# A chunked GRU on eight cores: gate sums in PSUM banks of their own, and products in three sweeps

### What does this kernel compute?

```python
# x: (4, 512, 512); cond: (4, 512), the initial state; all float32
def cell(h, x):
    gi = x @ W_ih + b_ih
    gh = h @ W_hh + b_hh
    i_r, i_z, i_n = jnp.split(gi, 3, axis=-1)
    h_r, h_z, h_n = jnp.split(gh, 3, axis=-1)
    r = jax.nn.sigmoid(i_r + h_r)
    z = jax.nn.sigmoid(i_z + h_z)
    n = jnp.tanh(i_n + r * h_n)
    h_new = (1.0 - z) * n + z * h
    return (h_new, h_new)

def linear_bit(x, w, g):   # activations to 8 bits by row, weights ternary
    return jnp.einsum('bsd,od->bso', act_quant(rmsnorm(x, g)), ternary_quant(w))

hs = scan of cell over the 512 places of each of the 4 rows
h = silu(linear_bit(hs, w1, g1)) * linear_bit(hs, w2, g2)   # hidden 2048
out = x + linear_bit(h, w3, g3)
```

### What was edited?

The eight PSUM banks become one tensor. Banks 0 to 5 hold the sums: of each gate (candidate from h, reset, update) a bank for even and one for odd steps, with four places of 128 columns in each. The 16 products of 384 columns of a step become three sweeps of 16 products of 128 columns, in the order reset, candidate, update, each with a semaphore; the products by the low weights and the `by_c` products are cut likewise. ScalarE opens reset and update in two activations of 128 columns, and reads the scale from a register. The candidate keeps the scale C: the part from x is multiplied by C on GpSimd once per place, and tanh takes the scale, so VectorE's product of sum and reset is a plain one; the state's scale goes into `1 - update`, so that product is plain too. Stored sums are taken out two steps later and not one. The x sums of the later places share one bank, and the transposed rows share that bank too. Some waits change their order.

```diff
-        bank = [ctx.enter_context(nc.psum_tensor(f"bank{i}", [P, OW], F32)) for i in range(8)]
-        sum_bank, x_bank, h_bank, shift_bank = bank[0:3], bank[3:5], bank[5:7], bank[7]
+        psum = ctx.enter_context(nc.psum_tensor("banks", [P, 8 * OW], F32))
+        bank = [psum[:, i * OW:(i + 1) * OW] for i in range(8)]
+        x_bank, rows_bank, shift_bank = bank[6], bank[6], bank[7]
+        of_gates = psum[:, 0:6 * OW].rearrange("p (b g n) -> p b g n", g=3, b=2)
+        HN, RESET, UPDATE = range(3)
...
+        def all_sums(t):
+
+            first = t // 2 % 4 * P
+            return of_gates[:, t % 2, :, first:first + P]
+
+        def sums(t, gate):
+
+            return all_sums(t)[:, gate, :]
...
+            def scale_x(first, places):
+
+                pool.wait_ge(x_sb, first + len(places))
+                pool.tensor_scalar(gates[:, places[0]:places[-1] + 1, quarter(3)],
+                                   gates[:, places[0]:places[-1] + 1, quarter(3)], C, None, ALU.mult)\
+                    .then_inc(xn_scaled, 1)
...
-                pool.wait_ge(opened_done, t + 1)
+                pool.wait_ge(update_done, t + 1)
...
-                    at_least(pe, gates_kept, c.stored(min(t - RING, LAST - 1)))
+                        pe.wait_ge(x_sb, BLIND + 3 if t == BLIND else max(t + 1, AHEAD))
+                    at_least(pe, gates_kept, c.stored(min(t - 4, LAST - 1)))
                 else:
-                    at_least(pe, gates_kept, c.stored(t - RING))
+                    at_least(pe, gates_kept, c.stored(t - 2))
                 s = place(t) if c is main_count else t
-                for m in range(KC):
-                    pe.matmul(sum_bank[t % RING][tile(m), 0:G3], by_c[:, tile(m)], gates[:, s, 0:G3], start=True,
-                              stop=False, skip_group_check=True)
-
-            def products(t, state, w):
+                for gate in (RESET, HN, UPDATE):
+                    for m in range(KC):
+                        pe.matmul(sums(t, gate)[tile(m), :], by_c[:, tile(m)], gates[:, s, quarter(gate)], start=True,
+                                  stop=False, skip_group_check=True)
+
+            def products(t, state, w, gate):
 
                 for k in range(KC):
                     for j in range(KC):
-                        last = pe.matmul(sum_bank[t % RING][tile(j), 0:G3], state[:, tile(k)], w[:, k, j, :],
+                        last = pe.matmul(sums(t, gate)[tile(j), :], state[:, tile(k)], w[:, k, j, quarter(gate)],
                                          start=False, stop=False, skip_group_check=True)
                 return last
...
-                    products(t, change_hi[:, t % RING, :], whh_hi).then_inc(sums_ps, 1)
+                    products(t, change_hi[:, t % RING, :], whh_hi, RESET).then_inc(reset_ps, 1)
+                    products(t, change_hi[:, t % RING, :], whh_hi, HN).then_inc(hn_ps, 1)
+                    products(t, change_hi[:, t % RING, :], whh_hi, UPDATE).then_inc(update_ps, 1)
...
-                    products(t - 1, change_hi[:, (t - 1) % RING, :], whh_lo).then_inc(rest_ps, 1)
+                    at_least(pe, gates_kept, main_count.stored(t - 3))
+                    products(t - 1, change_hi[:, (t - 1) % RING, :], whh_lo, RESET)
+                    products(t - 1, change_hi[:, (t - 1) % RING, :], whh_lo, HN)
+                    products(t - 1, change_hi[:, (t - 1) % RING, :], whh_lo, UPDATE).then_inc(rest_ps, 1)
...
-                    sums, scale = gates[:, s, :], 1.0
+                    for gate, row, done in ((RESET, reset, reset_done), (UPDATE, update, update_done)):
+                        act.activation(row, gates[:, s, quarter(gate)], ACT.Sigmoid).then_inc(done, 1)
+                    scale = 1.0
                 else:
-                    act.wait_ge(sums_ps, c.inputs(t))
-                    sums, scale = sum_bank[t % RING], INV_C
-                act.activation(opened[:, :], sums[:, P:G3], ACT.Sigmoid, scale=scale).then_inc(opened_done, 1)
+                    act.wait_ge(reset_ps, c.inputs(t))
+                    act.activation(reset, sums(t, RESET), ACT.Sigmoid, scale=inv_c).then_inc(reset_done, 1)
+                    act.wait_ge(update_ps, c.inputs(t))
+                    act.activation(update, sums(t, UPDATE), ACT.Sigmoid, scale=inv_c).then_inc(update_done, 1)
+                    scale = inv_c
                 act.wait_ge(inner_done, t + 1)
-                act.activation(inner[:, :], inner[:, :], ACT.Tanh).then_inc(cand_done, 1)
+                act.activation(inner[:, :], inner[:, :], ACT.Tanh, scale=scale).then_inc(cand_done, 1)
...
+                dve.wait_ge(reset_done, t + 1)
                 if mode == "blind":
                     dve.tensor_tensor(inner[:, :], reset, bias[:, quarter(0)], ALU.mult).then_inc(inner_a, 1)
                 else:
-                    dve.scalar_tensor_tensor(out=inner[:, :], in0=sum_bank[t % RING][:, quarter(0)], scalar=INV_C,
-                                             in1=reset, op0=ALU.mult, op1=ALU.mult).then_inc(inner_a, 1)
+                    dve.wait_ge(hn_ps, c.inputs(t))
+                    dve.tensor_tensor(inner[:, :], sums(t, HN), reset, ALU.mult).then_inc(inner_a, 1)
                 dve.wait_ge(inner_a, t + 1)
+                if BLIND <= t < STEPS and mode != "full":
+                    dve.wait_ge(xn_scaled, max(t - AHEAD + 1, 0) + 1)
                 dve.tensor_tensor(inner[:, :], inner[:, :], gates[:, s, quarter(3)], ALU.add).then_inc(inner_done, 1)
 
             def share_of_new(t):
 
-                dve.tensor_scalar(keep_new[:, :], update, -1.0, 1.0, ALU.mult, ALU.add).then_inc(keep_done, 1)
+                dve.wait_ge(update_done, t + 1)
+                dve.tensor_scalar(keep_new[:, :], update, NEG_H, H_SCALE, ALU.mult, ALU.add).then_inc(keep_done, 1)
+                dve.wait_ge(cand_done, t + 1)
                 dve.wait_ge(keep_done, t + 1)
                 if t <= BLIND:
                     at_least(dve, h_full, t - 1)
-                dve.wait_ge(cand_done, t + 1)
-                dve.scalar_tensor_tensor(out=share_new[:, t % 2, :], in0=inner[:, :], scalar=H_SCALE, in1=keep_new[:, :],
-                                         op0=ALU.mult, op1=ALU.mult).then_inc(new_done, 1)
+                dve.tensor_tensor(share_new[:, t % 2, :], inner[:, :], keep_new[:, :], ALU.mult).then_inc(new_done, 1)
...
-                if BASE < t and stored(kind(t - 1)):
-                    keep_gates(t - 1)
+                if BASE + 1 < t and stored(kind(t - 2)):
+                    keep_gates(t - 2)
```

More of the change, by code:

```diff
@@ L127, in gru_ffn_program @@
         unsettled_count = sb("unsettled_count", [1, 1], I32)
-        W_SCALE, H_SCALE, C, INV_C, INV_H = (sc[:, i:i + 1] for i in range(5))
+        W_SCALE, H_SCALE, C, INV_C, INV_H, NEG_H = (sc[:, i:i + 1] for i in range(6))
         H_MAX = sc[:, 7:8]
@@ L193, in gru_ffn_program @@
                              "wtanh_done", "wq_done"))
-        STEP_NAMES = ("sums_ps", "turned_ps", "opened_done", "cand_done", "inner_a", "inner_done",
+        STEP_NAMES = ("reset_ps", "hn_ps", "update_ps", "turned_ps", "reset_done", "update_done", "cand_done", "inner_a", "inner_done",
                       "keep_done", "new_done", "flat_done", "change_done", "change_a", "low_done", "old_done",
@@ L199, in gru_ffn_program @@
         STEP_SEMS = [sem(n) for n in STEP_NAMES]
-        (sums_ps, turned_ps, opened_done, cand_done, inner_a, inner_done, keep_done, new_done, flat_done,
+        (reset_ps, hn_ps, update_ps, turned_ps, reset_done, update_done, cand_done, inner_a, inner_done, keep_done, new_done, flat_done,
          change_done, change_a, low_done, old_done, less_done, h_full, base_kept, gates_kept, hist_done, shift_ps,
          start_done) = STEP_SEMS
-        rest_ps, table_set = (sem(n) for n in ("rest_ps", "table_set"))
+        rest_ps, table_set, xn_scaled = (sem(n) for n in ("rest_ps", "table_set", "xn_scaled"))
         settled_sb, all_settled, count_sb, pass_ended, pe_go, act_go, pool_go, hist_ready = (
@@ L248, in x_home @@
         def x_home(i):
-            first = (x_bank[0], x_bank[1], h_bank[0], h_bank[1], sum_bank[2], sum_bank[0], sum_bank[1])
-            return first[i] if i < len(first) else x_bank[i % 2]
+            return bank[i % 7] if i < AHEAD else x_bank
         def x_before(i):
-            return i - 1 if i > TOGETHER + 3 else (i % 2 + 1 if i > TOGETHER + 1 else 0)
+            return i if i > AHEAD else (7 if i == AHEAD else (i - 6 if i > 6 else 0))
         def x_part(t, late_part):
@@ L284, in tanh_pieces @@
             return pieces([t0 + 1 for t0 in MEAN], t)
-        TOK_BANK, XQ_BANK, HIDDEN_BANK, DOWN_BANK = (3, 0), (4, 1), (2, 3), (0, 1)
+        TOK_BANK, XQ_BANK, HIDDEN_BANK, DOWN_BANK = (7, 0), (7, 1), (2, 3), (0, 1)
         LAST_N = NBLK * NOC - 1
@@ L334, in _, with less_base @@
                 .then_inc(hn_sb, 1)
+            def scale_x(first, places):
```

(65 more changed lines are left out.)

### Where does the old version spend its time?

The page is one execution under the profiler, slowest core; times in us unless marked ns, Lnnn a source line. Parts: engine busy times, 40 slices in busy tenths (PEclk is TensorE's granted clock), DMA queues, the critical chain, the costliest instruction groups (busy, mean ns, idle before and its releaser), DMA issues.

```text
span 291.6 us, 6681 instructions; the slowest of 8 cores (288.8 to 291.6 us)
## 1 busy us (share of the span) xinstructions
PE 192.5 (66%) x2546; PEld 83.7 (29%) x2546; DVE 186.0 (64%) x564; ACT 139.6 (48%) x334; POOL 110.5 (38%) x235
## 2 busy tenths in 40 slices
PE   0399879998865555655665555644675536788592
PEld 0144334343332222322322222212222213334241
DVE  0013778876667777666577777655656867488961
ACT  2005541443535555645535556555346553666930
POOL 0020303332333333345455555344578723357400
PEclk9999999999999999999999999999559695799688
DMA  6999996000000433300003453500000000000001
GB/s 118 334 321 336 335 215 176 2 3 3 0 2 0 147 146 144 142 7 0 4 2 97 138 147 102 172 0 2 1 0 3 1 0 0 2 0 0 0 37 44
DMA packets 6580, 23.23 MB, mean 80 GB/s; under 512 B 512, under 2 KB 904, under 8 KB 5392
## 3 DMA queue, kind: packets, MB, share of 16 engines
q1 hardware_dynamic: 6080, 22.55, 25.0%
q10 hardware_dynamic: 464, 0.22, 0.3%
HBM read 22.24 MB, written 0.52 MB: 78 GB/s over the span
## 4 chain that ended last, share of the span: by engine, by line
DVE 37%; PE 29%; ACT 16%; issue 7%; POOL 4%; DMA 4%; DVEq 1%; SPq 0%; POOLq 0%; ACTq 0%
PE bank L534 14%; PE bank L502 8%; ACT opened L724 7%; DVE inner L900 6%; DVE share_new L912 6%; DVE inner L903 6%; ACT inner L726 5%; DVE change_hi L932 5%; DVE change_flat L928 5%; DMA stage<-w_ih 4%; PE bank L601 3%; DVE whh_lo L975 2%; DVE late L1048 1%; DVE gates L891 1%; PE bank L527 1%
## 5 line engine op out<-in xcount | busy, mean ns | idle before, releaser
L534 PE MATMUL bank<-whh_hi,change_hi 128*32 128x384 f16 x848 | 48.0, 350 | 69.5 <-DVE change_hi L932 69.5
L502 PE MATMUL bank<-stage 128*32 128x384 f32 x512 | 47.6, 505 | 12.3 <-DMA stage<-w_ih 12.3
L724 ACT ACTIVATE opened<-bank,sc 128x256 f32<-128x256 f32 x53 | 25.1, 474 | 59.5 <-PE bank L534 59.5
L340 POOL TENSOR_TENSOR share_old<-opened,hcur 128x128 f32<-128x128 f32 x52 | 25.5, 490 | 73.4 <-ACT opened L724 73.4
L534 PEld LDWEIGHTS bank<-whh_hi,change_hi 128*32 128x32 f16 x848 | 19.0, 99 | 104.5 <-DVE change_hi L932 96.0
L527 PE MATMUL bank<-gates,by_c 128*32 128x384 f32 x424 | 47.7, 529 | 1.6 <-DVE sc L1193 1.6
L355 POOL TENSOR_TENSOR hcur<-share_new,share_old 128x128 f32<-128x128 f32 x56 | 30.1, 538 | 43.3 <-DVE share_new L912 43.3
L726 ACT ACTIVATE inner<-inner 128x128 f32<-128x128 f32 x56 | 17.4, 311 | 45.7 <-DVE inner L903 45.7
L900 DVE SCALAR_TENSOR_TENSOR inner<-bank,sc,opened 128x128 f32<-128x128 f32 x53 | 18.5, 350 | 31.0 <-ACT opened L724 30.8
L840 ACT ACTIVATE raw<-raw,at 128x512 f32<-128x512 f32 x48 | 31.7, 707 | 0.0
L912 DVE SCALAR_TENSOR_TENSOR share_new<-inner,sc,keep_new 128x128 f32<-128x128 f32 x56 | 19.7, 353 | 17.2 <-ACT inner L726 17.1
(11 more groups left out here) (144 smaller groups left out, 237.0 us busy)
## 6 DMA issues: line engine op xcount, KB each, us to landing
raw<-w SPq DMA_DIRECT2D x12, 1024.0 KB, 6.8
stage<-w_ih SPq DMA_DIRECT2D x4, 768.0 KB, 14.6
stage<-w_hh SPq DMA_DIRECT2D x3, 768.0 KB, 19.5
stage<-x_t SPq DMA_DIRECT2D x1, 1024.0 KB, 8.8
gains<-g SPq DMA_DIRECT2D x1, 1024.0 KB, 29.0
stage<-w_hh SPq DMA_DIRECT2D x2, 384.0 KB, 21.8
gains<-g SPq DMA_DIRECT2D x2, 256.0 KB, 28.7
stage<-x_res SPq DMA_DIRECT2D x1, 512.0 KB, 8.2
```

What stands on the lines that cost most here:

```text
L502: return pe.matmul(x_home(i)[tile(j), P:], xT[:, k, tile(place(i))], wih[:, k, j, :], start=(k == 0), stop=(k == KC - 1), skip_group_check ...
L534: last = pe.matmul(sum_bank[t % RING][tile(j), 0:G3], state[:, tile(k)], w[:, k, j, :], start=False, stop=False, skip_group_check=True)
L724: act.activation(opened[:, :], sums[:, P:G3], ACT.Sigmoid, scale=scale).then_inc(opened_done, 1)
```

### What were the times without the change?

| what | value |
|---|---|
| times of three executions | 293.0, 305.88, 307.22 us; median 305.88 us |
| the profiled execution, slowest core | span 291.6 us |
| the other cores of it | 288.8 to 291.2 us |
| PE busy | 192.5 us (66%) |
| DVE busy | 186.0 us (64%) |
| ACT busy | 139.6 us (48%) |
| POOL busy | 110.5 us (38%) |
| chain that ended last | DVE 37%, PE 29%, ACT 16%, issue 7%, POOL 4%, DMA 4% |
| PE in 188 to 206 us | granted clock 0.95 |
| PE in 206 to 250 us | granted clock 0.71 |

### What was expected?

A chain across four engines, not one engine's work, was taken to bound most of the 56 steps; 19.5 us gained less 2, some 17 us, gave 276 us from 293.0, and 278 us was expected given the spread, between 266 and 292.

### Faster or slower?

Run time went up by 3.0%.

The changed kernel took 301.86 us (301.16 to 302.69), where I had forecast 278 with 292 as the upper end. The ratio to the kernel before is 1.0305, with a 95% interval of 1.0278 to 1.0332: 3% slower. Some executions of the kernels here are slowed by a lower clock on some of its cores, so all ratios compare executions without that alone, in which the kernel before takes 293 us (its median over all four is 299.5 us).

A forecast was written before the change was run, and what follows sets the result against it.

The forecast's parts named there:

- Three sweeps end about when the wide products did: TensorE's products in a recurrent step: sweeps end after about 0.4, 0.65 and 0.9 us; the wide products take 0.83 us.
- the reset third is ready early: Reset sigmoid starts after a third of the products, takes about 0.31 us, ends near 0.8 us instead of 1.35.
- The slower way that I had named: Narrow-tile waves costing 0.12 us: GpSimd's two products end near 3.3 us, 31 steps lose 0.35 us each, about 304 us.
- the row that I took it from: Profile row of eight 128-column passes, 0.61 us back to back, read as some 0.06 us a wave.
- GpSimd's branch becomes the binding one: In 32 steps with a difference to a base: update sigmoid to 1.25 us, GpSimd's two products to about 2.45, then the add.
- The sum, 19.5 us less 2: Gain over the recurrent steps, 6 + 9 + 4.5 = 19.5 us, less 2 us taken back: some 17 us.
- 6, 9 and 4.5: Gains in us: 12 steps without a base 0.5 each, 23 with one 0.4 each, 9 at lower clock 0.5 each.
- 2 us for the scaling on GpSimd and the weight work: Taken back from the gain for new scaling on GpSimd and VectorE's weight work that now meets the chain: 2 us.
- Nothing for the early steps: No gain in the 8 early steps, full on TensorE with x products of 1.47 us per half.

### Why was the prediction wrong?

The forecast was 278 us, about 15 us faster, with 292 us as the upper end; the kernel took 301.86 us, 3.05% slower. **The main cause is TensorE's instruction stream.** Cutting each product of 384 columns into three of 128 raises TensorE's instructions from 5,092 to 12,225, in a step with the second product, by the low part of the weights, from 80 to 240, and they arrive in pages of 256. One page follows another after 3.5 to 3.7 us at best and after 5.9 to 6.5 us when a 1 MB weight load is in the DMA engines, while a step of 3.12 us would use one up in 3.3 us. TensorE then stands still with all its data ready: 20.9 to 30.0 us by core, against at most 0.2 us before. With this part alone put into the kernel before (three sweeps, nothing else), it took 311.62 us, 5.7% more. After a stall of 3.63 us TensorE also had a lower granted clock, 0.50 from 112 to 118 us, where the kernel before had 1.00. With the loads of the second and third weight matrix cut to a sixteenth the changed kernel took 288.96 us. With 88 of the 240 instructions of such a step left out of it, its four executions took 279.39 to 285.73 us, where the kernel before takes 293.04.

The Trainium skill, "Runtime: NRT & Kernel Launch", section "Instruction fetch mechanics", describes this stream: 16 KiB blocks of 256 instructions, the next one fetched by the sequencer's own DMA queue while the present one runs. The trace agrees, with stalls 256 instructions apart. It also calls the cost of a block boundary "mostly hidden"; here the measurement differs, 28.8 us on the slowest core, and decides.

Point by point:

- *Three sweeps end about when the wide products did, and the reset third is ready early*: right. 48 narrow products took 0.85 us against 0.83, and the reset sigmoid starts 0.46 us after their start instead of 0.88. The slower way that I had named, a wave of four narrow tiles at 0.12 us, did not happen: 48 products, 12 waves, and the start of the next sweep are 0.68 us apart, 0.06 us a wave. The 0.06 us was not in the row that I took it from, as eight passes in 0.61 us are 0.08 us each; it came true all the same.
- *GpSimd's branch becomes the binding one, and the add starts 2.45 us after the products instead of 2.95*: 2.43 us, the number is right, but partly by luck, since the branch differs: GpSimd is done after 2.25 us, and VectorE's last product after 2.40. `1 - update` on VectorE took 0.49 us instead of 0.22, and the product after it 0.49 instead of 0.35. Two things seem to stand behind the first. Its two factors now come from memory in place of constants, the only change to the instruction itself, and with GpSimd idle beside it it still took 0.34 us (at 126.40 us, where GpSimd's product had ended at 126.32); started beside GpSimd's product (210.86 and 210.81) it took 0.49. The product after it took 0.29 us alone and 0.49 beside GpSimd's second product. The Trainium skill, "SBUF — State Buffer", section "Who interferes with whom", says that a VectorE instruction can hold or wait for a port pair that it shares with GpSimd; the step from 0.34 to 0.49 us and that from 0.29 to 0.49 us agree.
- *The sum, 19.5 us less 2, with no term for TensorE's instructions*: here the prediction failed. Its terms are near for a kernel whose pages are in time. From the input of step 12 to that of step 55 the kernel before took 166.6 us; the changed kernel without 44 of its 48 products by the low weights per step took 149.9 us, on a core that stood for only 1.8 us for want of instructions. That is 16.7 us less: 4.7 us in the steps without a base, 8.4 us in those with one and 3.6 us in the nine at low clock, where I had 6, 9 and 4.5. The slowest core of the changed kernel took 173.0 us for the same stretch. The difference of 23.2 us is mostly the late pages, with the low clock after the long stalls; what the missing products and the other core give to it was not taken apart. So the failed step is not a term that was mis-sized but one that was missing, and it was larger than the whole gain. I wrote down what the narrow products cost TensorE's array and not what they cost its program.
- *2 us for the scaling on GpSimd and the weight work*: 3.2 us were lost by step 12. The first scaling, of eight places at once, ran 2.85 us on GpSimd, and VectorE stood 2.29 us for it in step 3; TensorE stood 1.50 us for a late page in step 5.
- *Nothing for the early steps*: about right apart from that.

My first explanation after the result was too narrow as well. I took the weight loads for the whole reason; cutting them to a sixteenth gave 288.96 us and not 283, since pages are late without them. Where a stall without a large load is 0.2 to 2.0 us long, the loads make it up to 3.9 us on the slowest core, and that, with the lower clock behind it, accounts for about 13 us of the loss; the same cut gives the kernel before nothing (ratio 1.0002).

What stays open is how far ahead a page is asked for. With small loads the next page's packet started 1.0 to 1.2 us after TensorE had gone on, and TensorE went on again 2.3 to 2.7 us after the packet, so the 3.5 to 3.7 us look like one round trip that begins when TensorE enters a page; no run tested that.

### What carries over to other kernels?

Count instructions for each engine and each unit of time before a large matmul is cut into small ones: the array may not mind, but if 256 instructions are used up in less than about 3.7 us, or within the time of a bulk load, the engine waits for its program, as it did here. The sign in a profile is idle time that ends with "issue" in the middle of a run of equal matmuls, at places a fixed number of instructions apart, and more packets in the instruction queue. An early gate is worth having (2.43 us from the first product to the add, against 2.95), so look for it with fewer cuts, say reset apart and the other two together; that was not run here.

### What did the runs show of the hardware that I had not expected?

- A page of instructions queues behind a bulk load: with 0.86 MB in 2 us on the 16 DMA engines no page landed, and one did in the next microsecond; TensorE went on 2.3 to 2.5 us after its packet.
- The packet of the next page started only 1.0 to 1.2 us after TensorE had gone on from a stall, where it was late each time without a large load.
- Column tiles of 128 columns cost no more than wide ones: 48 in 0.85 us against 16 of 384 columns in 0.83, or 12 waves of four at 0.06 us.
- A stall for instructions can be followed by a lower clock: after 3.63 us of standing TensorE had a granted clock of 0.50 from 112 to 118 us, and 48 products took 1.52 us in place of 0.86.
- VectorE's `1 - update` over 128 x 128 took 218 ns with two constants, though GpSimd started a product 0.05 us after it; with its two factors from memory it took 0.34 us alone and 0.49 us when GpSimd had started a product 0.05 us before it.
